# End of a mixture-of-experts layer: six of eight tiles' weighted shares added by TensorE, and a token's two shares stored side by side

**Trace summary.** The page is one execution under the profiler, slowest core; times in us unless marked ns, Lnnn a source line. Parts: engine busy times, 40 slices in busy tenths (PEclk is TensorE's granted clock), DMA queues, the critical chain, the costliest instruction groups (busy, mean ns, idle before and its releaser), DMA issues.

```text
span 449.0 us, 9605 instructions; the slowest of 8 cores (433.1 to 449.0 us)
## 1 busy us (share of the span) xinstructions
PE 383.9 (85%) x3366; PEld 312.8 (70%) x3366; DVE 296.2 (66%) x794; ACT 208.7 (46%) x587; POOL 161.7 (36%) x271
## 2 busy tenths in 40 slices
PE   6898988998989999999999999868798498999600
PEld 4576666666877888688867887646788397999500
DVE  1999897986577963978968796984673054333154
ACT  3434434453489764666466665630231233444203
POOL 5110202010035433341554336636357246553302
PEclk9989999998999999999999999999799799999955
DMA  6993080803005702030301039493213102520062
GB/s 153 288 281 144 27 256 2 226 35 93 3 1 156 144 1 95 0 95 3 107 36 49 1 111 307 123 275 105 59 48 92 43 27 76 155 75 28 13 187 93
DMA packets 35054, 45.07 MB, mean 100 GB/s; under 512 B 7516, under 2 KB 29279, under 8 KB 34112
## 3 DMA queue, kind: packets, MB, share of 16 engines
q1 hardware_dynamic: 30880, 36.04, 28.0%
q0 software_dynamic: 2976, 7.38, 5.2%
q10 hardware_dynamic: 1152, 1.05, 0.7%
HBM read 30.79 MB, written 14.58 MB: 101 GB/s over the span
## 4 chain that ended last, share of the span: by engine, by line
PE 62%; DVE 17%; ACT 5%; issue 4%; another core or an unknown queue 4%; DMA 3%; POOL 2%; ACTq 1%; DVEq 0%; POOLq 0%
PE g_ps L68 11%; PE e_hps L68 7%; PE e_yps L68 6%; PE c_ring L1371 6%; PE c_ring L1387 4%; PE c_score L1357 4%; PE c_ring L61 4%; PE c_ring L63 4%; PE c_ring L62 4%; PE g_grp L445 3%; ACT g_diagonal L618 2%; DVE c_top L1596 2%; DVE c_PT L1591 1%; DMA e_share<-expert_shares 1%
## 5 line engine op out<-in xcount | busy, mean ns | idle before, releaser
L1274 POOL TENSOR_SCALAR c_E<-c_E,c_recip 128x256 f32<-128x256 f32 x128 | 60.3, 490 | 76.4 <-DVE c_recip L1602 76.4
L1532 ACT ACTIVATE c_E<-c_score,c_bias 128x256 f32<-128x256 f32 x128 | 58.9, 482 | 3.4 <-DVE c_bias L1598 3.4
L68 PE MATMUL e_yps<-e_w,e_hT 128*128 x184 | 46.0, 396 | 5.6 <-ACT e_hT L2262 5.6
L68 PE MATMUL e_hps<-e_xbT,e_w_of_block 128*128 128x128 f32 x368 | 48.0, 286 | 2.3 <-DVE e_w_of_block L2312 1.8
L68 PEld LDWEIGHTS e_hps<-e_xbT,e_w_of_block 128*128 128x128 f32 x368 | 45.7, 202 | 2.6 <-ACT e_xbT L2252 2.0
L1371 PE MATMUL c_ring<-s_ident,c_E 128*128 128x128 f32 x256 | 40.2, 283 | 5.5 <-POOL c_E L1274 2.8
L2262 ACT ACTIVATE e_hT<-e_hps,e_b_cols 128x128 f32<-128x128 f32 x92 | 26.2, 368 | 40.1 <-PE e_hps L68 28.4
L2323 DVE TENSOR_TENSOR e_y_sb<-e_yps,e_b_rows 128x256 f32<-128x256 f32 x23 | 9.8, 424 | 50.5 <-PE e_yps L68 40.5
L68 PEld LDWEIGHTS e_yps<-e_w,e_hT 128*128 128x128 f32 x184 | 35.0, 200 | 10.5 <-issue 6.3
L1371 PEld LDWEIGHTS c_ring<-s_ident,c_E 128*128 128x128 f32 x256 | 27.5, 142 | 16.8 <-issue 7.4
L1596 DVE TENSOR_REDUCE c_top<-c_score 128x4 f32<-128x1024 f32 x32 | 38.9, 1214 | 0.2 <-PE c_score L1357 0.2
(11 more groups left out here) (266 smaller groups left out, 985.5 us busy)
## 6 DMA issues: line engine op xcount, KB each, us to landing
e_w<-in_L_ffn_w_dram SPq DMA_DIRECT2D x16, 512.0 KB, 7.0
cross_values<-g_staged SPq DMA_DIRECT2D x3, 1024.0 KB, 4.7
dispatched_rows<-s_unfilled SPq DMA_DIRECT2D x1, 3036.0 KB, 21.9
c_V<-cross_values SPq DMA_DIRECT2D x2, 1024.0 KB, 6.4
g_x_in<-in_x_dram SPq DMA_DIRECT2D x4, 256.0 KB, 8.0
g_contexts<-in_ctx_dram SPq DMA_DIRECT2D x4, 256.0 KB, 7.0
c_w_values<-in_L_xattn_w_kv_dram SPq DMA_DIRECT2D x2, 512.0 KB, 9.2
c_c_in<-in_ctx_dram SPq DMA_DIRECT2D x4, 256.0 KB, 5.2
```

Of the source, the lines that this page charges most:

```text
L68: return nc.tensor.matmul(out, w, m, start=first, stop=last, skip_group_check=True)
L1274: ins = nc.gpsimd.tensor_scalar(e, e, recip[:, p % 4, j, tt:tt + 1], 1.0, ALU.mult, ALU.mult)
L1532: ins = nc.scalar.activation(E[:, p % 4, j, tt, :], score[:, 2 * (p % 2) + j, tt, :], ACT.Exp, bias=bias[:, p % 4, j, tt:tt + 1], scale=SCALE,
```

**Starting point.**

| | us |
|---|---|
| kernel before, median of 3 runs | 451.72 (447.01 to 454.2) |
| profiled execution, its own time | 450.76 |
| span of its slowest core (core 5) | 449.0 |
| spans of the eight cores | 433.1 to 449.0 |
| TensorE busy / VectorE busy, over the span | 383.9 / 296.2 |

**Task.**

```python
def _L0_ffn_ref(x, gate_w, gate_b, w1, b1, w2, b2):
    xf = x.reshape(b * t, c)                       # c = 256
    probs = jax.nn.softmax(xf @ gate_w + gate_b, axis=-1)
    gates, expert_idx = jax.lax.top_k(probs, K)    # K = 2 of E = 8
    h = jax.nn.relu(jnp.einsum('nc,ech->neh', xf, w1) + b1)
    expert_out = jnp.einsum('neh,ehc->nec', h, w2) + b2
    onehot = jax.nn.one_hot(expert_idx, E, dtype=xf.dtype)
    weights = jnp.einsum('nk,nke->ne', gates, onehot)
    out = jnp.einsum('ne,nec->nc', weights, expert_out)
    return out.reshape(b, t, c)
...
x = _layernorm(x + _L0_ffn_ref(x, ...), axis=-1)
```

**Patch.** The iota's pattern is changed so that a token's two shares become neighbouring rows of `expert_shares`: partition p of a load gets 16 consecutive rows, two for each tile, and one transfer of 256 KB loads both shares of a tile. Token t*128+p keeps its place p in tile t. Tiles 0 and 1 are added by VectorE as before. For tiles 2 to 7 VectorE makes twelve 128x128 diagonal matrices of the gate weights, in the place of the experts' first weights; TensorE multiplies the identity by the residual into PSUM, runs 24 products whose result is not used, and then, as each tile's shares land, adds diagonal times share twice. Statistics and normalisation read the sum from PSUM. For the last group VectorE makes the shift and also normalises the last tile, beside ScalarE's tile.

```diff
-                nc.gpsimd.iota(rows[:, :, :, D:D + 1].bitcast(I32), pattern=[[router.TOKENS, TOP], [P, TT], [0, 1]], base=n * T,
-                               channel_multiplier=1).then_inc(router.rows_made, 1)
+                nc.gpsimd.iota(rows[:, :, :, D:D + 1].bitcast(I32), pattern=[[1, TOP], [TOP, TT], [0, 1]], base=n * TT * TOP,
+                               channel_multiplier=router.TOKENS // P * TOP).then_inc(router.rows_made, 1)
...
+        LAST = TT - 1
+        IDLE = 24
+        ON_PE = list(range(GT, TT))
+        def sum_of(t):
+            if t < GT:
+                return at(t)
+            if t == LAST:
+                return yps[:, (BLOCKS - 1) % 2, 0:D]
+            g, n = t // GT, t % GT
+            bank = hps[:, g - 1] if g < GROUPS - 1 else xps[:, 0]
+            return bank[:, n * D:n * D + D]
+        diagonals = W1[:].rearrange("p e k n -> p (e k n)")
...
-        def load_share(queue, k, t):
-            src = shares[k * TOKENS + t * P:k * TOKENS + (t + 1) * P, :]
-            queue.dma_start(share[:, k * TT + t], src).then_inc(share_loaded[t], 16)
+        shares_of = shares.rearrange("(p j) d -> p j d", p=P)
+        def load_shares(queue, t):
+            queue.dma_start(share[:, t * TOP:(t + 1) * TOP], shares_of[:, t * TOP:(t + 1) * TOP, :]).then_inc(share_loaded[t], 16)
...
-            for t in range(TT):
-                load_share(sp, 0, t)
+            for t in range(0, TT, 2):
+                load_shares(sp, t)
...
+            pe.wait_ge(res_loaded, 32)
+            pe.wait_ge(y_made, BLOCKS - 1)
+            for g in range(1, GROUPS - 1):
+                both = hps[:, g - 1, 0:GT * D]
+                nc.tensor.matmul(both, ident[:], of_group(g).rearrange("p t d -> p (t d)"), start=True, stop=False, skip_group_check=True)
+            nc.tensor.matmul(sum_of(LAST - 1), ident[:], at(LAST - 1), start=True, stop=False, skip_group_check=True)
+            pe.wait_ge(y_made, BLOCKS)
+            nc.tensor.matmul(sum_of(LAST), ident[:], at(LAST), start=True, stop=False, skip_group_check=True)
+            idle_products(yps[:, BLOCKS % 2, 0:P], IDLE)
+            pe.wait_ge(diagonals_made, TOP * len(ON_PE))
+            for t in ON_PE:
+                pe.wait_ge(share_loaded[t], 16)
+                for k in range(TOP):
+                    mm = nc.tensor.matmul(sum_of(t), diagonal(k, t), share[:, t * TOP + k], start=False, stop=k == TOP - 1, skip_group_check=True)
+                mm.then_inc(tile_sums, 1)
...
-            for t in range(TT):
-                load_share(act, 1, t)
+            for t in range(1, TT, 2):
+                load_shares(act, t)
...
+            def make_diagonals():
+                ve.wait_ge(w_copied, BLOCKS)
+                for t in ON_PE:
+                    for k in range(TOP):
+                        dve.tensor_scalar(diagonal(k, t), ident[:], router.weight[:, k, t:t + 1], None, ALU.mult).then_inc(diagonals_made, 1)
+            def add_shares():
+                for t in range(GT):
+                    ve.wait_ge(share_loaded[t], 16)
+                    for k in range(TOP):
...
+                        dve.scalar_tensor_tensor(out=at(t), in0=share[:, t * TOP + k], scalar=router.weight[:, k, t:t + 1],
+                                                 in1=at(t), op0=ALU.mult, op1=ALU.add).then_inc(sums, 1)
...
+            def normalise_last():
+                ve.wait_ge(scales_made, GROUPS)
+                dve.tensor_tensor(shift[:, group(GROUPS - 1)], minus_mean[:, group(GROUPS - 1)], rstd[:, group(GROUPS - 1)],
+                                  ALU.mult).then_inc(rstd_made, 1)
+                dve.tensor_scalar(at(LAST), sum_of(LAST), mv[:, LAST, 0:1], rstd[:, LAST:LAST + 1],
+                                  ALU.subtract, ALU.mult).then_inc(last_made, 1)
```

More of the change, by code:

```diff
@@ L2082, in experts_pass @@
         y_ps = sem("y_ps"); y_made = sem("y_made"); y_stored = [sem(f"y_stored{n}") for n in range(YB)]
+        tile_sums = sem("tile_sums"); diagonals_made = sem("diagonals_made"); last_made = sem("last_made")
         share_loaded = [sem(f"share_loaded{t}") for t in range(TT)]
@@ L2090, in experts_pass, with diagonal @@
         group = lambda g: slice(g * GT, (g + 1) * GT)
+        LAST = TT - 1
[10 more added lines that the diff above has]
+        diagonals = W1[:].rearrange("p e k n -> p (e k n)")
+        def diagonal(k, t):
+            j = k * len(ON_PE) + t - GT
+            return diagonals[:, j * P:(j + 1) * P]
         used = [len(range(n, BLOCKS, YB)) for n in range(YB)]
-        def load_share(queue, k, t):
-            src = shares[k * TOKENS + t * P:k * TOKENS + (t + 1) * P, :]
-            queue.dma_start(share[:, k * TT + t], src).then_inc(share_loaded[t], 16)
+        shares_of = shares.rearrange("(p j) d -> p j d", p=P)
+        def load_shares(queue, t):
+            queue.dma_start(share[:, t * TOP:(t + 1) * TOP], shares_of[:, t * TOP:(t + 1) * TOP, :]).then_inc(share_loaded[t], 16)
         @block.sync
@@ L2106, in _ @@
                 sp.wait_ge(y_stored[n], 16 * used[n])
-            for t in range(TT):
-                load_share(sp, 0, t)
+            for t in range(0, TT, 2):
+                load_shares(sp, t)
             for g in range(GROUPS):
-                sp.wait_ge(res_made, (g + 1) * GT)
+                sp.wait_ge(res_made, min((g + 1) * GT, LAST))
+                if g == GROUPS - 1:
+                    sp.wait_ge(last_made, 1)
                 sp.dma_start(outr[:, group(g)], of_group(g)).then_inc(stored, 16)
@@ L2149, in _ @@
                 nc.gpsimd.tensor_tensor(rstd[:, group(g)], var[:, group(g)], neg_half[:, group(g)], ALU.pow).then_inc(scales_made, 1)
+                if g == GROUPS - 1:
+                    break
                 pool.wait_ge(scales_made, g + 1)
@@ L2293, in _ @@
                 for t in range(TT)[group(g)]:
-                    nc.scalar.activation(at(t), at(t), ACT.Identity, bias=shift[:, t:t + 1],
-                                         scale=rstd[:, t:t + 1]).then_inc(res_made, 1)
+                    if t != LAST:
+                        nc.scalar.activation(at(t), sum_of(t), ACT.Identity, bias=shift[:, t:t + 1],
+                                             scale=rstd[:, t:t + 1]).then_inc(res_made, 1)
         @block.vector
@@ L2348, in _ @@
                             EARLY + 3: [lambda: mark(3)], EARLY + 4: [lambda: total(3)], EARLY + 6: [last_element["weights"]]})
[L2351 to L2360, removed]
+            def make_diagonals():
[7 more added lines that the diff above has]
+                    for k in range(TOP):
+                        if k:
+                            ve.wait_ge(sums, t * TOP + k)
+                        dve.scalar_tensor_tensor(out=at(t), in0=share[:, t * TOP + k], scalar=router.weight[:, k, t:t + 1],
+                                                 in1=at(t), op0=ALU.mult, op1=ALU.add).then_inc(sums, 1)
             def statistics(g):
-                ve.wait_ge(sums, (g + 1) * TOP * GT)
+                if g == 0:
+                    ve.wait_ge(sums, TOP * GT)
                 for t in range(TT)[group(g)]:
-                    ins = dve.bn_stats(stats[:, t], at(t))
+                    if g:
+                        ve.wait_ge(tile_sums, t + 1 - GT if g == GROUPS - 1 else g * GT)
+                    ins = dve.bn_stats(stats[:, t], sum_of(t))
                 ins.then_inc(tail_chain, 1)
@@ L2376, in variances @@
                 dve.tensor_scalar(var[:, group(g)], mv[:, group(g), 1], EPS, None, ALU.add).then_inc(var_made, 1)
+            def normalise_last():
[4 more added lines that the diff above has]
+                                  ALU.subtract, ALU.mult).then_inc(last_made, 1)
+            make_diagonals()
             ve.wait_ge(res_loaded, 32)
-            add_shares(0)
+            add_shares()
             for g in range(GROUPS):
                 statistics(g)
-                if g + 1 < GROUPS:
-                    add_shares(g + 1)
                 variances(g)
+            normalise_last()
 PLACE_WORDS = 8
```

**Forecast.** VectorE bounded the end before; afterwards the transfers may. Statistics ending at 437.3 to 437.8 instead of 442.0 save 4.2 to 4.7 us, the last group about 0.6: in sum 5 us, 451.7 becoming 446.5 us, range 442 to 450.

**Outcome.** Faster: a run takes 0.68% less time than it did.

| | before | after |
|---|---|---|
| median of 20 runs, us | 450.29 | 446.96 |
| ratio of the times, 95% interval | | 0.9932 (0.9913 to 0.9951) |
| span of the slowest profiled core, us | 449.0 (core 5) | 445.9 (core 7) |
| span of core 5, us | 449.0 | 445.6 |

What follows compares the result with a forecast made beforehand.

Steps and rivals of the forecast that it cites:

- twelve of VectorE's sixteen additions are gone from the path: After the last scatter, on VectorE: twelve additions taken off, 5.8 us of work, so VectorE no longer sets the end.
- The 7 us forecast for the stretch without waits: VectorE's remaining four additions, eight statistics and four groups' small operations take 7 us, ending by 437.
- from the first tile's landing at 430 us: Start of VectorE's remaining work after the change: first tile landed at 430 us, remaining work ended by 437.
- 1 us of gain to the longer pieces: Loads of the shares: tile 7 lands at about 436.2, or some 1 us earlier if pieces twice as long move better.
- should stay at full clock … and keep up with the transfers: TensorE at the end: busy until about 431, then twelve products in 5.2 us at full clock, keeping up with transfers.
- the prediction's strongest way to the other side: TensorE's products at half clock behind idle ones, 12 x 0.85 us from 432: tile 7 ends at 442.5, time 452.5.
- The premise, that the clock falls 2.7 us after the last product: TensorE before the change: fell to half clock 2.7 us after its last product; residual and idle products should prevent it.
- the last tile's landing and two products after it as the last term: Tile 7 lands about 436.2; two products of 0.43 us, handing over 0.1, statistics 0.42: statistics end at 437.3 to 437.8.
- The end of the chain: After the last statistics: last group's shift on VectorE and its two tiles on two engines save about 0.6 us more.
- The diagonals: Making them, twelve small operations, falls in VectorE's wait of 6.35 us and costs nothing.

**Why the prediction was right, and which of its steps failed.**

The forecast was 446.5 us, 5 us less; measured are 446.96 us against 450.29, or 3.1 us less by the ratio. The direction was right. The gain was forecast 2 us too large, and the time came out within half a microsecond partly by luck: the forecast started from a median of 451.7 us from three runs, and twenty runs gave 450.29, so that two errors of like size cancelled.

**The main cause of the gain: twelve of VectorE's sixteen additions are gone from the path.** This step of the prediction held. TensorE's sums with the old layout and the old sixteen transfers gave a ratio of 0.9894 (0.9846 to 0.9943) to the kernel before; the new layout and its transfers with VectorE's sums gave 1.0033 (0.9994 to 1.0072). On core 5 VectorE's stretch from first addition to last statistics went from 12.0 to 7.9 us. The kernel with TensorE's sums also has the new end of the chain (shift and last tile on VectorE), which no run took out by itself; in core 5's rows it brings 0.25 us in all, against the 4.1 of the stretch. The 7 us forecast for the stretch without waits was near: with half of TensorE's products left out it took 6.7 us.

**The step that failed first: "from the first tile's landing at 430 us".** The prediction kept the old landing time, and even gave 1 us of gain to the longer pieces. They did end the transfers 2 us sooner (434.3 for 436.4 us on core 5), but the first tile came later: 7.6 to 7.8 us after the last block's result on five cores, and 9.7 to 10.4 on three, against 6.3 to 6.8 on all cores before. The path hangs on the first tile: with the new layout and VectorE's sums the faster finish took VectorE's waits for data away (10.7 us from first addition to last statistics, for 11.1 to 12.8 before), but the first addition came 1.9 us later on average, and the mean time from the last result to the end (the tail) was 26.2 us for 25.4. The new order of the rows and the larger transfers do this together. With both, in four kernels, the first tile came after more than 9 us on 9 of 32 cores; with the new order and sixteen transfers of 128 KB on none of eight (the latest at 8.9), with the old order and eight of 256 KB on none of eight (the latest at 8.3), with both old on none of 16. Eight cores are few for such a count, but the time from the first packet to the first addition says the same: 2.1 to 2.3 us with both old, 2.6 and 2.4 with one of them new, 3.5 in the change. With the old order and eight transfers of 256 KB the tail was 21.8 us on average, where the change has 23.5 and the kernel before 25.4. Part of the lateness is neither: on the three late cores the first packet moved 5.8 to 6.1 us after the last result, for 4.5 on the others, and with the old order single cores show 5.4 and 5.8 too; the cause of that stays open.

In the new order a transfer reads 128 rows that lie 16 KB apart, and the transfers start slowly. The Trainium skill ("DMA: Bandwidth & Descriptors", in its section on latency and other measured facts) tells of copies that slow down when the rows of neighbouring partitions lie a large power of two apart in HBM (207 GB/s at 512 KiB, 103 at 4 MiB), and offers shared memory channels as an inference. The runs here are at 16 KB, far below those distances, and show a slow start only: 336 and 372 KB in the first 2 us from the first packet (means of eight cores, eight and sixteen transfers), against 491 to 510 KB in the three kernels with the old order, and 404 GB/s on core 5 later on. That channels are the reason was not tried, nor whether the distance counts or only that the rows are not neighbours.

**The second: "should stay at full clock … and keep up with the transfers".** Neither was true everywhere. The 24 idle products, which were to keep TensorE's clock up until the shares come, ended when they were forecast to, 7.8 us after the last block's result (at 431.0 on core 5 and 428.2 on core 7). But the shares were not there: TensorE waited 1.9 us on core 5 and 3.3 us on core 7, one of the late ones, and there its clock fell from 2.4 to 1.2 GHz (granted 1.00, then 0.50) about 0.5 us after it had started on the shares. It was back at 1.00 before the last four products. The eight products of tiles 2 to 5 took 5.4 us where they take 3.7 at full clock, and the tail was 25.5 us. Core 0 fell as it started, after a wait of 3.35 us, and core 2 during its wait of 3.9 us. In a kernel with 32 idle products a core that was as late as core 7 kept its clock and ended after 23.8 us: 1.65 us of cost, from this one pair. Halving the clock for all twelve products was the prediction's strongest way to the other side, at 6 us; it came true in part on three of eight cores. The premise, that the clock falls 2.7 us after the last product, came from one core and is 2.5 us by its rows; on the eight cores of the kernel before it fell 2.5 to 5.2 us after. With TensorE's sums and the old layout one core fell after a wait of 2.40 us, and another kept its clock through 2.87. No run leaves the idle products out, so what they are worth as a whole is not shown. The Trainium skill ("TensorE: Matmul & The Clock Gate", Part 1) says that the throttled clock is the default and that activity lifts it; the trace agrees, with 0.50 in the granted clock after the wait on core 7 and 1.00 through all of core 5's products, after a wait of 1.9 us.

**The third: the last tile's landing and two products after it as the last term.** The prediction let TensorE keep up with the transfers, so that only tile 7's two products follow the last landing. On core 5 tile 7 had landed by 434.3 us, 2 us before the forecast, but TensorE reached it only after ten other products: twelve products in a row from 432.90 took 5.4 us and ended at 438.3. The last statistics ended at 438.8 where 437.3 to 437.8 was forecast. The limit was a chain behind tile 2's landing and not the last landing. (On some cores a later tile was late and stopped the chain once more, as on core 3, where it waited about 0.3 us before tile 4.) Its weight is small: with half of the products left out the tail was 0.7 us shorter on early cores.

**The end of the chain** was sized right up to the last normalised tile: from the last statistics to there 2.84 us became 2.24, the forecast 0.6. Of that, 0.35 us was lost again between the last normalised tile and the end of the span (4.24 us before, 4.58 after, on core 5); no run looked for the reason. The diagonals, 2.43 us of VectorE's time, fell into its wait for the shares, as forecast.

The sum on core 5: 4.1 us from VectorE's shorter stretch, 0.95 us given back by the later first landing, 0.6 gained and 0.35 lost at the end, 3.4 in all. On the three late cores nothing was gained (tails of 25.5 to 27.3 us against 25.0 to 26.3 on the same cores before), and one of them was the slowest core of the profiled execution. Over all eight cores the mean tail fell by 1.8 us, from 25.4 to 23.5.

How much more than 3.1 us the whole kernel would gain without late cores stays open. The kernel with the old rows and eight transfers has the shorter tails, but its ratio, 0.9933 (0.9891 to 0.9974), is no better than that of the change.

**What to carry to other kernels.**

When work is taken off the engine that follows a load, the time of the first landing becomes the start of everything: read from the trace when the first piece lands, and not only when the last does or how many GB/s flow. A larger transfer with another order of the rows in DRAM can finish sooner and start later; try each of the two alone as well. Idle products that are to bridge a wait must be sized by the latest core, since the cores that fell to half clock had the longest tails; more of them need not be enough, as the latest core fell to half clock with 32 as well.

**What was not expected of the hardware.**

- The same eight loads, in the same program, landed their first 256 KB 4.1 us after issue on one core and 6.1 on another (cores 5 and 7), and the late cores differed from kernel to kernel. Of the 2 us between them 1.6 passed before the first packet moved (0.9 us after issue on core 5, 2.5 on core 7). On core 7 the DMA engines are then shown as busy (0.80 to 0.90) while they move 162 to 266 GB/s, for 371 to 404 later on.
- With the old row order, eight transfers of 256 KB reached 347 to 383 GB/s in packets of 1,024 bytes on core 3. Sixteen of 128 KB in the same packets moved between 140 and 362 GB/s in the full microseconds of core 5 before. So much of the rate that the longer packets seemed to bring was there without them.
- The granted clock fell to half at very different times after TensorE's last product, in the same program: 2.5 us on one core of the kernel before, 5.2 on another. So one core's figure is no measure of how long a wait is safe.
